# One of the last four residual additions made by ScalarE and GpSimd instead of VectorE

## What was changed

The addition of chunk 76 (`HANDED`, chunk 1 of the last image) is left out on VectorE. ScalarE, after its last `y_hi`, scales `out_ps` of that chunk by 1/16 into a slot of `xn_piece`, and GpSimd adds that to the image. The count of `added` then skips that chunk, and the mix of chunk 79, which takes its slot of `out_ps`, waits for ScalarE's scaling. SyncE stores the chunks of the last image in the order 0, 2, 1, 3, 4, and among its waits at the end the one for the last image's stores now comes last.

```diff
--- before.py
+++ after.py
@@ -111,6 +111,7 @@
 def build(nc, x_in, tables_in, out):
     B = x_in.shape[0]
     T = B * NCH
+    HANDED = T - 4
     x_d = x_in.rearrange("b c h w -> b c (h w)")
     out_d = out.rearrange("b c h w -> b c (h w)")
 
@@ -196,6 +197,8 @@
         y_lo_made = sem("y_lo_made")
         mixed = sem("mixed")
         added = sem("added")
+        tail_scaled = sem("tail_scaled")
+        tail_added = sem("tail_added")
 
         def pixels(ap, c):
             return ap[:, ROW0[c] * HW:(ROW0[c] + ROWS[c]) * HW]
@@ -344,13 +347,16 @@
                         if t == load_step(m, q):
                             load(m, q)
 
-            for c in range(NCH):
-                sp.wait_ge(added, NCH * (B - 1) + c + 1)
+            for c in (0, 2, 1, 3, 4):
+                if NCH * (B - 1) + c == HANDED:
+                    sp.wait_ge(tail_added, 1)
+                else:
+                    sp.wait_ge(added, NCH * (B - 1) + c + (1 if NCH * (B - 1) + c < HANDED else 0))
                 sp.dma_start(pixels(out_d[B - 1, :, :], c),
                              pixels(images[:, (B - 1) % XR, :], c)).then_inc(stored[(B - 1) % XR][0], 16)
 
             for s in range(XR):
-                for q in range(len(QUARTERS)):
+                for q in reversed(range(len(QUARTERS))):
                     own = [m for m in range(s, B, XR) if m < B - 1]
                     sp.wait_ge(stored[s][q], 16 * (len(own) + (NCH if s == (B - 1) % XR and q == 0 else 0)))
 
@@ -395,6 +401,12 @@
             def part_mix():
                 pool.wait_ge(mix_scaled, 2)
                 nc.gpsimd.tensor_tensor(mix_w16[:, 1, :], mix_rows, mix_w16[:, 0, :], ALU.subtract).then_inc(mix_made, 1)
+
+            def add_tail(t):
+                m, c = divmod(t, NCH)
+                pool.wait_ge(tail_scaled, 1)
+                px = pixels(images[:, m % XR, :], c)
+                nc.gpsimd.tensor_tensor(px, xn(t), px, ALU.add).then_inc(tail_added, 1)
 
             def stack_rest(m):
                 for copy in range(COPIES):
@@ -420,6 +432,7 @@
                 low_part(t)
                 if t % NCH == NCH - 1:
                     stack_rest(t // NCH)
+            add_tail(HANDED)
 
         @block.scalar
         def _(act):
@@ -457,6 +470,13 @@
                 act.wait_ge(y_made, t + 1)
                 nc.scalar.activation(y_sb[:, t % YS, 0, 0:n], y_ps[:, t % YR, 0:n], ACT.Identity,
                                      scale=y_scale[:, 0:1]).then_inc(y_hi_made, 1)
+
+            def scale_tail(t):
+
+                wait_low(act, T - 1)
+                act.wait_ge(mixed, t + 1)
+                nc.scalar.activation(xn(t), out_ps[:, t % OR, 0:ROWS[t % NCH] * HW], ACT.Identity,
+                                     scale=1.0 / Y_SCALE).then_inc(tail_scaled, 1)
 
             def deviation(m):
                 act.wait_ge(group_var_made, m + 1)
@@ -504,6 +524,7 @@
 
                 for i in range(normalised(t), normalised(t + 1)):
                     normalise(i)
+            scale_tail(HANDED)
 
         @block.vector
         def _(dve):
@@ -707,7 +728,8 @@
                     scale_and_bias(2)
                 chain(t, 3)
             for t in range(mixed_by(T - 2), T):
-                add_residual(t)
+                if t != HANDED:
+                    add_residual(t)
 
         @block.tensor
         def _(pe):
@@ -738,7 +760,9 @@
 
             def mix(t):
                 n = ROWS[t % NCH] * HW
-                wait(pe, added, t + 1 - OR)
+                wait(pe, added, min(t + 1 - OR, HANDED))
+                if t == HANDED + OR:
+                    pe.wait_ge(tail_scaled, 1)
                 pe.wait_ge(y_lo_made, t + 1)
                 for k, (w, y) in enumerate(((0, 0), (0, 1), (1, 0))):
                     for j in range(TILES):
```

## The program it belongs to

```python
def _gn(v, G=32, eps=1e-5):
    g = v.reshape(B_, G, C_ // G, H_, W_)
    m = jnp.mean(g, axis=(2, 3, 4), keepdims=True)
    s = jnp.var(g, axis=(2, 3, 4), keepdims=True)
    return ((g - m) / jnp.sqrt(s + eps)).reshape(v.shape)

# conv(x): xc, xh, xv, xd1, xd2 are the channels 0-31, 32-55, 56-79, 80-103, 104-127
yc = _dwconv(xc, cen_tensor)                       # 3x3
yh = _dwconv(xh, dir_tensor[:, None, :])           # 1x5
yv = _dwconv(xv, dir_tensor[:, :, None])           # 5x1
yd1 = _dwconv(xd1, dir_tensor[:, :, None] * eye)   # diagonals
yd2 = _dwconv(xd2, dir_tensor[:, :, None] * eye[:, ::-1])
out_cen = mix(cen2cen, yc) + mix(par2cen, yh + yv) + mix(dia2cen, yd1 + yd2)
od_cen = mix(cen2dir, yc)
out_dirs = [od_cen + mix(dir2dir, t) for t in (yh, yv, yd1, yd2)]

x = x + conv(_gn(x))                               # float32, (128, 128, 48, 48)
```

## Where the time went without the edit

| | |
|---|---|
| median of 3 runs | 227.96 us (227.55 to 228.3) |
| profiled execution | 228.96 us |
| its span on the slowest core | 227.2 us (other cores 224.8 to 225.8) |
| PE, share of the span | 90% |
| DVE | 76% |
| ACT | 71% |
| POOL | 62% |
| DMA, mean | 299 GB/s |

### Profiler output for the unedited kernel

How to read it: one execution, slowest core, us unless ns; L and a number is a source line. 1 busy time by engine, 2 the same in 40 slices (tenths; PEclk the granted TensorE clock), 3 DMA queues, 4 the chain that set the end, 5 groups by cost and what they waited for, 6 DMA issues and landing times.

```text
span 227.2 us, 9691 instructions; the slowest of 8 cores (224.8 to 227.2 us)
## 1 busy us (share of the span) xinstructions
PE 204.8 (90%) x4127; PEld 164.1 (72%) x4127; DVE 171.9 (76%) x406; ACT 161.4 (71%) x254; POOL 139.8 (62%) x178
## 2 busy tenths in 40 slices
PE   0089998889799999999999999999898999999992
PEld 0045685557599985869999989698675799976780
DVE  3778799875988788779988859795978865546453
ACT  7254978999488887868888869798687888532230
POOL 9935788789734949585767767585847577620000
PEclk9999999999999999999999999999999999999998
DMA  7999994999998899999999999999998929496225
GB/s 160 240 319 343 339 321 163 314 333 370 359 364 304 311 306 336 362 348 374 319 357 316 382 294 383 268 368 378 380 367 297 323 94 359 154 354 241 92 109 177
DMA packets 30570, 68.02 MB, mean 299 GB/s; under 512 B 6976, under 2 KB 20416, under 8 KB 30528
## 3 DMA queue, kind: packets, MB, share of 16 engines
q1 hardware_dynamic: 23664, 54.34, 69.8%
q0 software_dynamic: 6720, 12.91, 16.4%
q10 hardware_dynamic: 144, 0.17, 0.2%
HBM read 19.05 MB, written 18.87 MB: 167 GB/s over the span
## 4 chain that ended last, share of the span: by engine, by line
PE 77%; DVE 9%; ACT 4%; DMA 3%; issue 2%; POOL 2%; SPq 1%; DVEq 0%; POOLq 0%; ACTq 0%
PE y_ps L733 54%; PE out_ps L746 18%; PE out_ps L773 4%; DMA images<-x 3%; DVE piece_stats L528 3%; DVE y_sb L615 2%; ACT split L442 2%; ACT xn_piece L436 2%; DVE images L622 1%; POOL stacked L269 1%; DVE spread L542 1%; ACT y_sb L458 1%; POOL split L383 1%; PE stat_ps L757 1%; PE stat_ps L765 1%
## 5 line engine op out<-in xcount | busy, mean ns | idle before, releaser
L733 PE MATMUL y_ps<-stacked,conv_w 128*32 128x480 f16 (+1 forms) x2880 | 172.9, 361 | 2.8 <-issue 2.7
L733 PEld LDWEIGHTS y_ps<-stacked,conv_w 128*32 128x32 f16 x2880 | 123.1, 96 | 27.5 <-issue 5.2
L383 POOL TENSOR_TENSOR split<-xn_piece,split 128x480 f16<-128x480 f32 (+1 forms) x75 | 76.9, 1034 | 50.6 <-ACT split L442 48.6
L458 ACT ACTIVATE y_sb<-y_ps,y_scale 128x480 f16<-128x480 f32 (+1 forms) x80 | 51.4, 642 | 39.5 <-PE y_ps L733 39.5
L746 PE MATMUL out_ps<-y_sb,mix_w 128*32 128x480 f16 (+1 forms) x960 | 77.9, 358 | 0.1
L615 DVE SCALAR_TENSOR_TENSOR y_sb<-y_ps,y_scale,y_sb 128x480 f16<-128x480 f32 (+1 forms) x80 | 54.7, 684 | 24.4 <-ACT y_sb L458 24.2
L442 ACT ACTIVATE split<-images,norm_bias,norm_scale 128x480 f16<-128x480 f32 (+1 forms) x80 | 60.2, 761 | 3.6 <-DVE norm_bias L570 3.6
L528 DVE BATCH_NORM_STATS2 piece_stats<-images 128x6 f32<-128x480 f32 (+1 forms) x80 | 49.4, 630 | 15.1 <-DMA images<-x 15.0
L436 ACT ACTIVATE xn_piece<-images,norm_bias,norm_scale 128x480 f32<-128x480 f32 (+1 forms) x71 | 54.1, 764 | 7.3 <-DVE norm_bias L570 6.9
L622 DVE SCALAR_TENSOR_TENSOR images<-out_ps,images 128x480 f32<-128x480 f32 (+1 forms) x80 | 49.9, 627 | 0.0
L746 PEld LDWEIGHTS out_ps<-y_sb,mix_w 128*32 128x32 f16 x960 | 44.3, 96 | 7.3 <-DVE images L622 0.6
(11 more groups left out here) (40 smaller groups left out, 46.5 us busy)
## 6 DMA issues: line engine op xcount, KB each, us to landing
stacked<-split SPq DMA_DIRECT2D x42, 299.8 KB, 4.8
stacked<-split POOLq DMA_DIRECT2D x84, 149.9 KB, 5.3
out<-images SPq DMA_DIRECT2D x49, 240.0 KB, 6.2
images<-x SPq DMA_DIRECT2D x48, 240.0 KB, 6.8
images<-x SPq DMA_DIRECT2D x16, 432.0 KB, 6.6
out<-images SPq DMA_DIRECT2D x15, 432.0 KB, 7.2
stacked<-split SPq DMA_DIRECT2D x6, 375.0 KB, 3.9
stacked<-split SPq DMA_DIRECT2D x6, 224.5 KB, 4.1
```

Of the source, the lines that this page charges most:

```text
L383: nc.gpsimd.tensor_tensor(rows(split[:, m % NR, 1, :], at, ROWS[c]), xn(t).rearrange("p (r w) -> p r w", w=HW), rows(split[:, m % NR, 0, : ...
L458: nc.scalar.activation(y_sb[:, t % YS, 0, 0:n], y_ps[:, t % YR, 0:n], ACT.Identity, scale=y_scale[:, 0:1]).then_inc(y_hi_made, 1)
L733: mm = nc.tensor.matmul(y_ps[WIDE * j:WIDE * (j + 1), t % YR, 0:ROWS[c] * HW], conv_w16[:, j, k, :], rows(stacked[:, m % ER, j, :], BASE + ...
```

## Measured

Run time went up by 1.3%.

The changed kernel takes 231.18 us (230.28 to 231.61, 6 runs) against 227.75 us of the kernel before in the same comparison: a ratio of 1.0129, with a 95% interval of 1.0104 to 1.0155. It is slower by about 3 us. The profiled execution took 231.04 us, with a span of 229.2 us on its slowest core (core 7; the others 227.4 to 228.7).

The account below looks back on a forecast made before the run. The prediction took TensorE to bound the main part, untouched by the change; in the tail, 0.1 us from the transfers and perhaps 0.1 us from the waits made 0.2 us of 227.96, so 227.8 us, range 227.2 to 228.4.

Parts of the forecast that it names:

- the landing of the last one: Last seven microseconds: the order ends when the last of five stores lands; the drain was to end at nearly the same time.
- GpSimd's addition: Tail of the last image: the addition handed to GpSimd takes 1.03 us by its nearest row, ending near 222.7 us.
- The way to the other side: Tail: GpSimd's float32 addition takes 2 us or more, delaying stores 3 and 4: 228.8 us; slower by over 0.3%, chance 0.10.
- VectorE's part: Last four additions on VectorE: one fewer, 0.56 us less, so VectorE ends near 223.15 us.
- ScalarE's scaling: After the last y_hi: takes about 0.65 us, ends near 221.6 us, and doesn't hold the last addition up.
- The issue of the last store: SyncE's stores at the end: the last is issued near 223.45 us instead of 223.75, 0.3 us earlier.
- queueing in the transfers: Last stores, DMA engines full: some 0.8 us of landing is queueing, losing most of the gain; 0.1 us counted.
- the last waits: SyncE's end: waiting for the last store's semaphore last takes three fulfilled waits from behind the landing, perhaps 0.1 us.
- the step that up to the landing nearly nothing is gained: Tail through the last store's landing: the drain of transfers ends at nearly the same time, 0.1 us gained.

## Looking back

### Why the prediction was wrong

The prediction was 227.8 us with a range of 227.2 to 228.4, and 0.70 for no change; the measured time was 231.18 us against 227.75.

**The main cause.** GpSimd, when its last instruction is an addition or a memset, needs about 7.0 us more before its part of the program is over (its drain, the instruction with which each engine ends), and the program ends only when all engines have. In the kernel before, GpSimd's last instruction was a DMA issue at 200.0 us and its drain was over at 209.2, 17.7 us before SyncE's, so it cost nothing. The change gave GpSimd an addition that ended at 222.02 us, so its drain ended at 229.0 us, 3.2 us after SyncE had seen the last store land (225.8 us). Of the 7.0 us of drain, 3.8 ran beside the stores. Two experiments show it: with the addition put on VectorE, and the rest of the change kept, the kernel took 227.84 us, 1.0002 of the time before; and with no part of the change at all, but a memset of 0.10 us on GpSimd that nobody waits for, placed after the last y_lo, the kernel before took 230.17 us, 1.0088 of its time. Moved ten microseconds earlier the memset cost nothing (1.0002), and behind the last addition it cost 1.0186. From the start of the last y_hi, the end of the program came at 9.46 us after the change and at 6.61 before, as means over the cores: about 2.9 us, or 1.25% of 227.75, inside the measured interval of 1.0104 to 1.0155.

Of drains the Trainium skill, VectorE: DVE Perf Modes, section "The DRAIN you can't avoid", says that those which the runtime puts ahead of and behind a kernel take about 12 ns, constant, on all five engines. The drains here are put down to a line of the kernel itself, and no run shows whether they are of that kind. SyncE's agrees with the figure, with 7 to 13 ns. GpSimd's doesn't: its record is 7,052 or 7,053 ns, a memset of 100 ns included, on all 24 cores of the profiled executions of the three kernels with a memset, and the measurement decides.

**The step that failed: "the landing of the last one"** was taken as the end of the order. The prediction gave the last seven microseconds as an order (the last y_hi, y_lo, additions, stores, that landing), and left out that every engine has to reach its end. The trace of the kernel before had a number for it: GpSimd's drain record of 9.2 us, 8.6 of them after its last DMA issue, at the end of a program whose other drains took 0.01 to 0.85 us. It sat on a line that isn't among the costliest groups of the page, since it cost nothing there. Added to the 222.7 us at which GpSimd's addition was forecast to end, 8.6 us give 231.3, over 4 us behind the program's end at 227.0: too much, as behind an addition it turned out to be 7.0, but enough to forecast a loss. In the sum the term is +3.2 us on the profiled core, where it was zero.

**The way to the other side** that was named, a GpSimd addition of 2 us or more that holds up the stores and leads to 228.8 us, is not what happened. The addition took 1.21 us, and SyncE waited 0.3 us for it.

**VectorE's part was right.** Forecast were 0.56 us less on VectorE; from the last y_hi's start the additions ended after 2.89 us instead of 3.39, 0.50 less. ScalarE's scaling took 0.57 us (0.65 forecast) and ran beside the last y_lo.

**GpSimd's addition was a little undersized.** 1.03 us were taken from a row with float16 output, which is also a mean over two sizes: its 128x480 additions alone took 1.07 us. With float32 output it took 1.21 us. By the Trainium skill, GPSIMD Engine Reference, section "3.1 Elementwise — side-by-side cycle accounting", an add of 2048 float32 elements takes 4497 ns; in proportion that is an estimate of 1.05 us for 480, and the trace is above it.

**The issue of the last store was to come 0.3 us earlier; it came about 0.05 us earlier.** From the last y_hi's start the issues of the chunks 2, 1, 3 and 4 came at 1.84, 2.50, 2.87 and 3.36 us (221.39, 222.05, 222.42 and 222.91 less 219.55), against a last one at about 3.42 us in the kernel before. The store of chunk 1 waited for GpSimd, the next two stood behind it, and they followed at 0.37 and 0.49 us rather than 0.33. That delay on SyncE took most of the gain, where queueing in the transfers was forecast to: with an issue only 0.05 us earlier they had little left to take. What was counted in the end, 0.2 us of gain with the last waits, stood against 0.07 us in the trace (6.54 to 6.47 us from the last y_hi's start until the stores are seen landed, as means over the cores), which is less than the readings resolve. So the step that up to the landing nearly nothing is gained came out, but mostly for another reason.

### What to carry to other kernels

Before an idle engine is given work near the end of a kernel, look at the drain with which it ends: add it to the end of its new last instruction and compare with the end of the program. With the addition and the memset of this case GpSimd's last instruction had to end 7.0 us ahead of the program's end to cost nothing, whatever its size and though nobody waited for the memset; for this kernel that is before the last y_hi begins. Behind a DMA issue it would be more. Where a trace has an idle stretch after the last transfer, as here from 225 us on, look for an engine that isn't finished: read the last line of every engine, not the name that the wait carries.

### What the runs showed of the hardware

GpSimd's drain took 6.95 us after a memset of 0.10 us and 6.99 us after an addition of 1.21 us (8.20 us of record less 1.21); in these kernels the records of the 8 cores agree within 0.01 us. Behind a DMA issue of up to 0.58 us the record was 8.58 to 9.98 us in the kernel before and 8.15 to 9.21 with the addition on VectorE, so 7.6 to 9.4 us from the issue's end. The drains of the others were 0.58 to 0.59 us on ScalarE, 0.64 to 0.82 us on TensorE, 0.67 to 1.20 us on VectorE and 0.01 us on SyncE, and these include what of their last instruction was still under way. While core 7 stood idle for it in the kernel after, its granted clock was 0.50 from 225 us to the end at 229.2, 1.2 GHz of 2.4; TensorE had been busy for 0.77 of the microsecond from 221 on and idle since. At half the clock for 4.2 us the tail alone takes 2.1 / 229.2, or 0.9 percentage points, from the mean granted clock of the run (0.983 there, 0.996 before). It costs nothing, since TensorE has no work left. The rest lies between 30 and 90 us (0.96 in the first half and 0.98 in the second, 1.00 before), and yet the last y_hi of core 7 began at 219.55 us, no later than the 220.31 before. So a mean clock has to be read stretch by stretch before it is taken for a cause.
